# Expert stage of a gated attention block: second choice of experts in single pieces, its weights a chunk later, down products of the last two groups two chunks later

## The chip, the cores and the metric

The kernel runs on one core of one Trainium2 chip. A core has a matrix engine (TensorE, PE in the rows; its weight loads PEld), VectorE (DVE), ScalarE (ACT), GpSimd (POOL) and SyncE (SP), which issues most DMA transfers here. The metric is the time of one execution in device microseconds (us).

## The reference, cut to what matters

Eight sequences of 256 tokens with 128 features go through 16-head attention with a distance bias, a gated residual, and then a layer of experts; only the last part is touched.

```python
scores = softmax(xf @ gate_w.T) + gate_b          # 16 experts in 4 groups
keep   = the 2 groups with the highest sum of their two best scores
idx    = top_k(scores of the kept groups, 2)      # two experts for each token
h      = silu(xf @ We1 + be1) * (xf @ We3 + be3)  # every expert, 64 wide
y      = sum over experts of combine[t, e] * (h @ We2 + be2)
z      = silu(xf @ ws1 + bs1) * (xf @ ws3 + bs3) @ ws2 + bs2   # shared expert
x      = x + tanh(g_ffn) * (y + z)
```

## The kernel before, in words

Each engine has its own instruction list, written out by hand, and the lists meet only in semaphores; an engine works strictly in its list's order, so a wait holds everything behind it. The attention stage ends near 140 us; the rest is the expert stage.

The expert stage computes all experts for all tokens. The 2048 tokens are 4 groups of 512 (g = 0 to 3). In a group two experts of 64 make one chunk of 128, so there are 8 routed chunks, and one chunk for the shared expert: 9 chunks a group, 36 chunks c in all. The shared chunk stands first in groups 0 to 2 and last in group 3. Group 2 is c = 18 to 26, group 3 is c = 27 to 35.

- `hidden(c)` on TensorE makes the two hidden sums with six products of 512 columns (L1385 to L1387). Even chunks use `bank_s`, odd ones `bank_t` and `bank_t2`, so `hidden(c)` must wait until `gated(c-2)` has read its bank.
- `gate(c)` on ScalarE (L1110) is the silu of one half; `gated(c)` on VectorE (L951) multiplies in the other half and writes `u`, one of 13 buffers.
- GpSimd (L557) multiplies `u` of a routed chunk by the routing weights `cb`, spread over partitions, into `hid`, one of 4 buffers. So the multiplication for the r-th routed chunk waits for the down product of the one four routed chunks earlier. A shared chunk has no such step.
- `down(c)` on TensorE (L1408) multiplies by the second weights and adds into the group's output bank; it shows as two matmul passes. The second down product of a group is preceded by one product for the bias (L1407).
- Once a group's nine down products are done: `y_evict` on ScalarE (L1122), `y_transposed` on TensorE (L1415, four transposes), `finish` on VectorE (L957), which adds the residual and writes the one buffer `outb` (shown as `w`, part of a weight tile), and the DMA `y_out` from it (L396). `finish(g)` waits until the DMA of group g-1 has left `outb`.

The routing weights come in two parts, one for groups 0 and 1, one for groups 2 and 3. `choose(1, piece)` on VectorE, pieces 0 to 7 (L743 to L816), computes the second part from the scores; the last instruction (L815) raises `cc_ready`. Then `weights_t(g)` on TensorE transposes them (L1363), `weights_out(g)` on ScalarE copies them out (L1116, L1117), and SyncE writes them to `combine_scratch` in memory (L400), reads them back spread over partitions in eight transfers of 256 KB (L408), and only then looks at its next order. SyncE's order is: weights of group 2, output of group 0, weights of group 3, output of groups 1, 2, 3.

TensorE, VectorE and ScalarE each walk a loop over t (`for t in range(DRAIN, CHUNKS + LAG)`, L975, L1134, L1435), whose turn t holds the work of chunk t plus what tables put there: `WEIGHTS_AT` (turns of `weights_t`), `OUT_AT` (turns of `y_transposed`; `finish` comes one turn later, behind `gated`), and the number of down products done through turn t:

```python
def downs_through(t):
    return DOWNS[t] if t < len(DOWNS) else min(t - LAG + 1, CHUNKS)
```

In a turn TensorE does `hidden(t)`, then a `weights_t` if due, then the down products due, then a `y_transposed` if due. Before the change, from turn 14 on, turn t holds `down(t - 5)`.

Of the kernel before, what the change touches and what calls it, by code (L numbers as in the profile page):

```python
# [78 lines left out]
U_BUFS = 13  # L79
H_BUFS = 4  # L80
CB_BUFS = 6
LAG = 5
DRAIN = 4
WEIGHTS_AT = (5, 6, 20, 21)
OUT_AT = (15, 23, 32)
DOWNS = (0,) * 4 + (1,) * 6 + (2, 4, 6, 8)
LOGITS_AT = (8, 9, 12, 13)
NB1 = 2 * CH + 1

# [71 lines left out]
def downs_through(t):  # L161

    return DOWNS[t] if t < len(DOWNS) else min(t - LAG + 1, CHUNKS)


def program(nc, x, ctx_in, g_xattn, g_ffn, gate_w, gate_b, We1, be1, We2, be2, We3, be3,
            ws1, bs1, ws2, bs2, ws3, bs3, const_in, masks_dram, out):
    ctx = ExitStack()
    with ctx:
# [392 lines left out]
        def _(dve):  # L562
# [83 lines left out]
            def tile_stats_2(group):  # L646

                first, last_b = STAT_GROUPS[group]
                dve.wait_ge(x1_ready, 2 * last_b)
                for t in range(TPB * first, TPB * last_b):  # L650
                    last = v.bn_stats(stats2[:, t, :], xs[:, t, :])
                last.then_inc(stat2_done, 1)

            def merge_stats_2(group):
                first, last_b = STAT_GROUPS[group]
                dve.wait_ge(stat2_done, group + 1)
                for t in range(TPB * first, TPB * last_b):
                    last = v.bn_aggr(mv2[:, t, :], stats2[:, t, :])
                last.then_inc(aggr2_done, 1)

            def variance_2(group):

                part = slice(TPB * STAT_GROUPS[group][0], TPB * STAT_GROUPS[group][1])
                dve.wait_ge(aggr2_done, group + 1)
                v.tensor_scalar(var2[:, part], mv2[:, part, 1], EPS, None, ALU.add).then_inc(var2_ready, 1)
# [6 lines left out]
            def shift_2(group):  # L672

                part = slice(TPB * STAT_GROUPS[group][0], TPB * STAT_GROUPS[group][1])
                dve.wait_ge(rstd2_ready, group + 1)
                v.scalar_tensor_tensor(shift2[:, part], mv2[:, part, 0], -1.0, rstd2[:, part], ALU.mult,
                                       ALU.mult).then_inc(shift2_ready, 1)

            def low(group):

                first, last_b = STAT_GROUPS[group]
                dve.wait_ge(xth_ready, group + 1)
                at = slice(SEQ * first, SEQ * last_b)
                v.tensor_tensor(xTl[:, at], xt_target(group), xTh[:, at].bitcast(F32),
                                ALU.subtract).then_inc(xtl_ready, 1)
# [8 lines left out]
            def softmax_start(part):  # L694

                n, past = part_tiles(part), 4 * part
                here = ps_logit_last if part else logit[:, :, :]
                if part == 0:
                    dve.wait_ge(logit_out, EARLY_LOGITS)
                else:  # L700
                    dve.wait_ge(logit_done, EARLY_LOGITS + len(LOGITS_AT))
                v.tensor_reduce(shift[:, n], here, AX_X, ALU.max, negate=True).then_inc(soft_step, 1)
                dve.wait_ge(soft_step, past + 1)
                v.tensor_tensor(shifted[:, n, :], here, shift[:, n].unsqueeze(2).to_broadcast([P, PT, E]),
                                ALU.add).then_inc(logit_ready, 1)
# [4 lines left out]
            def softmax_end(part):  # L710

                n, past = part_tiles(part), 4 * part
                dve.wait_ge(e_ready, part + 1)
                v.tensor_reduce(total[:, n], e_val[:, n, :], AX_X, ALU.add).then_inc(soft_step, 1)
                dve.wait_ge(soft_step, past + 2)
                v.reciprocal(inv[:, n], total[:, n]).then_inc(soft_step, 1)
                dve.wait_ge(soft_step, past + 3)
                v.tensor_tensor(p_val[:, n, :], e_val[:, n, :], inv[:, n].unsqueeze(2).to_broadcast(all_e(part)),
                                ALU.mult).then_inc(soft_step, 1)
                dve.wait_ge(soft_step, past + 4)  # L720
                v.tensor_tensor(biased[:, n, :], p_val[:, n, :], gateb[:, :].unsqueeze(1).to_broadcast(all_e(part)),
                                ALU.add).then_inc(soft_done, 1)
# [121 lines left out]
            def unit_pair_out(ob, oj):  # L844

                m = 2 * ob + oj // 2
                dve.wait_ge(ot_done, UPB * ob + oj + 1)
                v.reciprocal(rsum[:, :, :], o[:, :, :, DH]).then_inc(recip_done, 1)
                dve.wait_ge(recip_done, m + 1)
                wait(dve, x1_ready, m - 1)  # L850
                if m == 0:
                    dve.wait_ge(tg_ready, 1)
                v.scalar_tensor_tensor(onorm[:, oj // 2, :, :].rearrange("p n (h d) -> p (n h) d", d=DH),  # L853
                                       o[:, :, :, 0:DH].rearrange("p n h d -> p (n h) d"), tg[:, 0:1],
                                       rsum[:, :, :].rearrange("p n h -> p (n h)").unsqueeze(2).to_broadcast(
                                           [P, 2 * TPB * HPU, DH]), ALU.mult, ALU.mult).then_inc(o_read, 1)
# [83 lines left out]
            def gated(c):  # L940
                k, slot = expert_of(c), c % SLOTS
                sums = ps_h[sums_of(c)][1]
                old = c - U_BUFS
                if old >= 0:
                    if expert_of(old) == RCH:
                        dve.wait_ge(w2_done, old + 1)
                    else:
                        dve.wait_ge(hid_done, routed_before(old) + 1)
                dve.wait_ge(h3_done, c + 1)
                dve.wait_ge(silu_done, c + 1)  # L950
                v.scalar_tensor_tensor(u[:, c % U_BUFS, :], sums, bcol[:, CH + k:CH + k + 1],  # L951
                                       s1[:, slot, :], ALU.add, ALU.mult).then_inc(u_done, 1)

            def finish(g):
                dve.wait_ge(yt_done, g + 1)
                wait(dve, out_sent, 16 * g)
                v.scalar_tensor_tensor(outb, ps_yt.rearrange("p (n d) -> p n d", n=GT), tg[:, 1:2],  # L957
                                       xs[:, GT * g:GT * (g + 1), :], ALU.mult, ALU.add).then_inc(out_ready, 1)
# [15 lines left out]
            unit_pair_out(B - 1, 3)  # L974
            for t in range(DRAIN, CHUNKS + LAG):  # L975
                if t < CHUNKS:
                    gated(t)
                if t == 5:
                    tile_stats_2(EARLY)
                    merge_stats_2(EARLY)  # L980
                    variance_2(EARLY)
                if t == 6:
                    shift_2(EARLY)
                if t == 8:
                    low(EARLY - 1)
                if t == 11:
                    low(EARLY)
                if t == 13:
                    softmax_start(1)
                    softmax_end(1)  # L990
                if 14 <= t < 18:
                    choose(1, t - 14)
                if t in (18, 19):
                    choose(1, 2 * t - 32)
                    choose(1, 2 * t - 31)
                if t - 1 in OUT_AT:
                    finish(OUT_AT.index(t - 1))
            finish(NG - 1)
# [3 lines left out]
        def _(act):  # L1002
# [103 lines left out]
            def gate(c):  # L1106
                k, slot = expert_of(c), c % SLOTS
                act.wait_ge(h1_done, c + 1)
                wait(act, u_done, c - SLOTS + 1)
                s.activation(s1[:, slot, :], ps_h[sums_of(c)][0], ACT.Silu, bias=bcol[:, k:k + 1]).then_inc(silu_done, 1)  # L1110
# [21 lines left out]
            for c in range(1, DRAIN):  # L1132
                gate(c)
            for t in range(DRAIN, CHUNKS + LAG):  # L1134
                if t < CHUNKS:
# [8 lines left out]
                if t == 13:  # L1144
                    softmax_exp(1)
                if t in WEIGHTS_AT:
                    weights_out(WEIGHTS_AT.index(t))
                for g in range(NG):
# [5 lines left out]
        def _(pe):  # L1154
# [279 lines left out]
            hidden(3)  # L1434
            for t in range(DRAIN, CHUNKS + LAG):  # L1435
                if t < CHUNKS:
# [5 lines left out]
                if t in LOGITS_AT:  # L1442
                    late_logits(LOGITS_AT.index(t))
                if t in WEIGHTS_AT:
                    weights_t(WEIGHTS_AT.index(t))
                for d in range(downs_through(t - 1), downs_through(t)):
                    down(d)
                if t in OUT_AT:
                    y_transposed(OUT_AT.index(t))
            y_transposed(NG - 1)  # L1450
# [22 lines left out]
```

## Time and profile before

| what | us |
|---|---|
| median of 3 runs (237.04 to 238.23) | 237.23 |
| the profiled execution, its own time | 237.65 |
| its span, first to last instruction | 235.9 |
| TensorE busy in the span | 212.9 (90%) |
| VectorE busy | 170.9 (72%) |
| ScalarE busy | 141.5 (60%) |
| GpSimd busy | 115.4 (49%) |

All rows come from the one profiled execution; its times count from the first instruction. Its own time is 1.75 us more than its span and 0.42 us more than the median. Busy shares are averages over stages with different limits, so what matters is read from single waits and from the order of instructions at a place.

### The profile page before, as it was taken

The numbers are of one execution on the slowest core, as the hardware profiler recorded it, in microseconds if no ns is written. First come the engines' busy times: TensorE is split into PE (matmuls) and PEld (weight loads), VectorE is DVE, ScalarE is ACT, GpSimd is POOL, SyncE is SP. The second block draws the span as 40 slices with busy tenths as digits, with TensorE's granted clock in tenths as the row PEclk, the third lists the DMA queues.
The fourth block names the chain that finished last, engine by engine and source line by source line (L and its number), as shares of the span: only waits on it lengthen the run. The fifth ranks groups of instructions, "written<-read, shape, count | busy, mean of one in ns | idle before, by whom it ended". The sixth has DMA issues, their size and how long they took to land.

```text
span 235.9 us, 6341 instructions
## 1 busy us (share of the span) xinstructions
PE 212.9 (90%) x2411; PEld 141.3 (60%) x2413; DVE 170.9 (72%) x416; ACT 141.5 (60%) x224; POOL 115.4 (49%) x185
## 2 busy tenths in 40 slices
PE   8668799999999999998988999999999698899992
PEld 2235566666676666666665667776666365566651
DVE  6997799999999899998899597633699822333421
ACT  3225799889878798788697683842732262234211
POOL 1674356577766576755212200178745005855540
PEclk9999999999999999999999999999999999999998
DMA  6990000000000000000000000395910049596001
GB/s 193 268 264 12 4 0 7 6 3 3 4 0 3 3 3 4 0 4 4 3 3 0 3 3 0 89 232 139 232 35 0 0 97 224 133 227 134 19 26 44
DMA packets 17097, 14.30 MB, mean 61 GB/s; under 512 B 5018, under 2 KB 12781, under 8 KB 17069
## 3 DMA queue, kind: packets, MB, share of 16 engines
q1 hardware_dynamic: 16774, 13.48, 24.3%
q8 instruction: 19, 0.31, 0.6%
q10 hardware_dynamic: 294, 0.44, 0.5%
q14 instruction: 10, 0.07, 0.1%
HBM read 12.73 MB, written 1.18 MB: 59 GB/s over the span
## 4 chain that ended last, share of the span: by engine, by line
PE 48%; DVE 31%; issue 7%; DMA 5%; ACT 4%; SPq 1%; POOL 1%; DVEq 0%; ACTq 0%; POOLq 0%
DVE negmax L631 14%; PE bank_av L1408 5%; PE bank_st L1408 4%; PE bank_av L1235 4%; DMA cb<-combine_scratch 3%; PE bank_s L1167 3%; PE bank_t L1385 3%; PE bank_t L1180 3%; PE bank_t L1387 2%; PE bank_t L1386 2%; PE bank_t L1208 2%; PE bank_s L1385 2%; PE bank_s L1387 2%; PE bank_s L1386 2%; DVE q2T L624 2%
## 5 line engine op out<-in xcount | busy, mean ns | idle before, releaser
L631 DVE TENSOR_REDUCE negmax<-bank_s 128x6 f32<-128x768 f32 x64 | 60.8, 950 | 5.9 <-PE bank_s L1196 5.1
L1026 ACT ACTIVATE prob<-bank_st 128x768 f32<-128x768 f32 x64 | 52.1, 814 | 11.5 <-PE bank_st L1224 10.1
L557 POOL TENSOR_TENSOR hid<-u,cb 128x512 f32<-128x512 f32 x32 | 40.6, 1282 | 37.4 <-DMA cb<-combine_scratch 19.8
L1020 ACT COPY qkT<-bank_t 128x1024 bf16<-128x1024 bf16 x32 | 32.3, 1008 | 7.1 <-PE bank_t L1180 7.1
L1167 PE MATMUL bank_s<-maskb 64*128 64x128 bf16 x256 | 18.4, 219 | 11.2 <-DVE negmax L631 9.5
L951 DVE SCALAR_TENSOR_TENSOR u<-bank_t,bcol,s 128x512 f32<-128x512 f32 x18 | 13.5, 749 | 20.6 <-ACT s L1110 17.6
L1110 ACT ACTIVATE s<-bank_t,bcol 128x512 f32<-128x512 f32 x18 | 12.4, 687 | 24.7 <-PE bank_t L1387 24.7
L476 POOL TENSOR_SCALAR qcat<-negmax 128x8 bf16<-128x8 f32 x28 | 6.5, 234 | 35.8 <-DVE negmax L638 35.8
L1167 PEld LDWEIGHTS bank_s<-maskb 64*128 64x128 bf16 x256 | 8.3, 94 | 25.4 <-issue 23.0
L1110 ACT ACTIVATE s<-bank_s,bcol 128x512 f32<-128x512 f32 x17 | 11.7, 687 | 18.9 <-PE bank_s L1387 18.8
L951 DVE SCALAR_TENSOR_TENSOR u<-bank_s,bcol,s 128x512 f32<-128x512 f32 x17 | 12.7, 748 | 13.1 <-ACT s L1110 7.5
L1385 PE MATMUL bank_t<-xTh,w13h 128*128 128x512 f32 x36 | 19.6, 544 | 1.0 <-DVE u L951 1.0
L1235 PE MATMUL bank_av<-prob,vcat 128*32 128x256 f32 x256 | 20.4, 391 | 0.1
L1167 PE MATMUL bank_st<-maskb 64*128 64x128 bf16 x256 | 18.1, 216 | 0.4 <-ACT prob L1026 0.4
L1385 PE MATMUL bank_s<-xTh,w13h 128*128 128x512 f32 x34 | 18.0, 530 | 0.0
L1180 PE MATMUL bank_t<-identb,qcat 128*128 128x128 bf16 x128 | 16.3, 222 | 1.9 <-DVE qcat L613 1.9
L1220 PE MATMUL bank_st<-q2T,qkT 53*128 53x256 bf16 x128 | 17.9, 270 | 0.0
L1196 PE MATMUL bank_s<-qkT 51*128 51x256 bf16 x128 | 17.9, 267 | 0.0
L1040 ACT COPY avT<-bank_av 128x256 f32<-128x256 f32 x32 | 12.0, 374 | 8.1 <-PE bank_av L1239 7.7
L495 POOL TENSOR_TENSOR xs<-onorm,xs 128x128 f32<-128x128 f32 x16 | 7.3, 456 | 19.3 <-DVE onorm L853 18.8
L1408 PE MATMUL bank_av<-hid,w 128*128 128x512 f32 x32 | 16.0, 597 | 0.0
L1180 PE MATMUL bank_t<-identb,kcat 128*128 128x128 bf16 x128 | 15.9, 219 | 0.0
(184 smaller groups left out, 528.1 us busy)
## 6 DMA issues: line engine op xcount, KB each, us to landing
cb<-combine_scratch SPq DMA_DIRECT2D x32, 256.0 KB, 5.8
w<-We_in SPq DMA_DIRECT2D x3, 512.0 KB, 3.9
y_out<-w SPq DMA_DIRECT2D x4, 256.0 KB, 4.6
xs<-x_in SPq DMA_DIRECT2D x1, 896.0 KB, 7.0
cs<-ctx_in SPq DMA_DIRECT2D x1, 896.0 KB, 9.7
maskf<-masks_in ACTq DMA_DIRECT2D x1, 320.0 KB, 4.0
w<-ws_in SPq DMA_DIRECT2D x3, 64.0 KB, 3.7
xs<-x_in SPq DMA_DIRECT2D x1, 128.0 KB, 3.0
```

Of the source, the lines that this page charges most:

```text
L557: g.tensor_tensor(hid[:, r % H_BUFS, :], u[:, c % U_BUFS, :], cb[:, part % CB_BUFS, r % CB_STEP, :], ALU.mult).then_inc(hid_done, 1)
L631: v.tensor_reduce(negmax[:, j % 2, 2 * a:2 * a + 2, :], bank_s[:, :, 0:3 * P].rearrange("p h (n s) -> p h n s", s=P), AX_X, ALU.max, negat ...
L951: v.scalar_tensor_tensor(u[:, c % U_BUFS, :], sums, bcol[:, CH + k:CH + k + 1], s1[:, slot, :], ALU.add, ALU.mult).then_inc(u_done, 1)
L1020: s.copy(qkT[:, j, :, :], ps_t).then_inc(qk_ready, 1)
L1026: s.activation(prob[:, j % 2, 2 * a:2 * a + 2, :], bank_st[:, :, 0:3 * P], ACT.Exp).then_inc(exp_done, 1)
L1110: s.activation(s1[:, slot, :], ps_h[sums_of(c)][0], ACT.Silu, bias=bcol[:, k:k + 1]).then_inc(silu_done, 1)
L1167: mm(blocks, spread[rows, :], edge[rows, :].unsqueeze(1).to_broadcast([ROWS, 2, ROWS]), start=part == 0, stop=False, skip_group_check=True)
L1180: last = transpose(ps_t[:, a, at:at + P], cat[:, odd, t, HPU * j + 2 * a:HPU * j + 2 * a + 2, :] .rearrange("p h r -> p (h r)"), identb[:, :])
L1196: last = mm(bank_s[:, p, P:3 * P], qkT[rows, j, a, P:SEQ], qkT[rows, j, a, SEQ:2 * SEQ], start=False, stop=True, skip_group_check=True)
L1235: mm(bank_av[h * QUAD:(h + 1) * QUAD, 0, 0:SEQ], vcat[:, odd, 0, HPU * j + h, :], prob[:, j % 2, h, 0:SEQ], start=True, stop=False, skip_g ...
L1385: mm(target, w13h[:, m, k, :], xTh[:, tokens], start=True, stop=False)
L1408: mm(ps_y[g % 2], w2[:, k, :], source, start=i == 0, stop=i == CH - 1).then_inc(w2_done, 1)
```

## The change

Pieces 4 to 7 of the second choice, which stood in pairs in turns 18 and 19, stand in turns 18, 19 and 20. `weights_t` and `weights_out` of groups 2 and 3 move from turns 20 and 21 to 21 and 22. `DOWNS` is written out to turn 23 and `LAG` grows from 5 to 7: through turn 22 turn t still holds `down(t - 5)`, turns 23 and 24 hold none, and from turn 25 on turn t holds `down(t - 7)`. So `down(18)` to `down(35)` come two turns later. The output of group 2 moves from turn 32 to 34; the output of group 1 stays at turn 23.

```diff
-LAG = 5
+LAG = 7
 DRAIN = 4
-WEIGHTS_AT = (5, 6, 20, 21)
-OUT_AT = (15, 23, 32)
-DOWNS = (0,) * 4 + (1,) * 6 + (2, 4, 6, 8)
+WEIGHTS_AT = (5, 6, 21, 22)
+OUT_AT = (15, 23, 34)
+DOWNS = (0,) * 4 + (1,) * 6 + (2, 4, 6, 8) + tuple(range(10, 19)) + (18,)
...
-                if 14 <= t < 18:
+                if 14 <= t < 21:
                     choose(1, t - 14)
-                if t in (18, 19):
-                    choose(1, 2 * t - 32)
-                    choose(1, 2 * t - 31)
+                if t == 20:
+                    choose(1, 7)
```

On VectorE, from the end of piece 4 (L790, L791) through piece 5 (L794 to L799) to the start of piece 6 (L802); `u<-bank_t` is `gated(19)`, `u<-bank_s` is `gated(20)`. One piece of the difference:

```order
 L790 TENSOR_TENSOR choice<-choice,wide 128x128
 L791 SCALAR_TENSOR_TENSOR choice<-choice 128x128
+L951 SCALAR_TENSOR_TENSOR u<-bank_t,bcol,s 128x512
 L794 TENSOR_REDUCE best<-choice 128x8
 L796 TENSOR_TENSOR choice<-choice,best 128x128
 L799 TENSOR_TENSOR choice<-choice,cst 128x128
-L951 SCALAR_TENSOR_TENSOR u<-bank_t,bcol,s 128x512
+L951 SCALAR_TENSOR_TENSOR u<-bank_s,bcol,s 128x512
 L802 TENSOR_REDUCE first_of<-choice 128x8
 L804 TENSOR_TENSOR choice<-first_of,cst 128x128
```

`gated(19)` now stands ahead of piece 5 instead of behind it, and `gated(20)`, which stood behind the whole choice, ahead of piece 6.

On TensorE, from the last product of `hidden(20)` to the first transposes of weights (L1363), before (the `bank_t` and `bank_t2` rows are `hidden(21)`):

```order
L1387 MATMUL bank_s<-xTh,w13l 128x512
L1363 MATMUL bank_st<-cst,ccat 64x128 x4
L1408 MATMUL bank_st<-hid,w2 128x512
L1385 MATMUL bank_t<-xTh,w13h 128x512
L1386 MATMUL bank_t<-xTl,w13h 128x512
```

And now, where every line number of TensorE is one smaller:

```order
L1386 MATMUL bank_s<-xTh,w13l 128x512
L1407 MATMUL bank_st<-hid,w2 128x512
L1384 MATMUL bank_t<-xTh,w13h 128x512
...
L1386 MATMUL bank_t2<-xTh,w13l 128x512
L1362 MATMUL bank_st<-cst,ccat 64x128 x4
L1407 MATMUL bank_st<-hid,w2 128x512
```

A down product and a whole `hidden` now stand ahead of the transposes that wait for the choice.

On TensorE, turns 23 to 27, before (`bank_av<-u,w2` is `down(18)`, L1415 the transposes of group 1's output, L1407 the bias product, `bank_av<-hid,w2` behind it `down(19)` and `down(20)`; each `hidden` is cut to its first row):

```order
L1408 MATMUL bank_av<-u,w2 128x512
L1415 MATMUL bank_ot<-cst,w13 128x128 x4
L1385 MATMUL bank_s<-xTh,w13h 128x512
...
L1407 MATMUL bank_av<-cT,be2r 128x512
L1408 MATMUL bank_av<-hid,w2 128x512
L1385 MATMUL bank_t<-xTh,w13h 128x512
...
L1408 MATMUL bank_av<-hid,w2 128x512
```

And now, from the same transposes on:

```order
L1414 MATMUL bank_ot<-cst,w13 128x128 x4
L1384 MATMUL bank_s<-xTh,w13h 128x512
...
L1384 MATMUL bank_t<-xTh,w13h 128x512
...
L1407 MATMUL bank_av<-u,w2 128x512
L1384 MATMUL bank_s<-xTh,w13h 128x512
...
L1406 MATMUL bank_av<-cT,be2r 128x512
L1407 MATMUL bank_av<-hid,w2 128x512
L1384 MATMUL bank_t<-xTh,w13h 128x512
```

Ahead of the last row here, `hidden(27)`, there now stand two down products fewer than before. On VectorE `finish(1)` keeps its place between `gated(24)` and `gated(25)`, and SyncE's list is the same.

## Rows read from the trace of the kernel before

In rows of waits the columns are engine, line, what it waited for, us in total, times, longest. In a timeline they are start, duration, engine, line, operation, tiles, count, and in brackets the idle time before it and what ended it; a matmul's duration includes a modelled end, so its cost is read from start to start. In a chain they are start, us, what. In a table of stretches they are the stretch, its length, busy us of PE, PEld, DVE, ACT, POOL with counts, the granted clock of TensorE (1.00 is full), the share of the DMA engines and GB/s.

**Rows 1.** Waits of TensorE between 175 and 210 us, all of them

```profile
PE bank_st L1363 <- DVE ccat L815: 2.0, 1, 2.0
PE bank_t L1385 <- DVE u L951: 1.0, 1, 1.0
PE bank_av L1407 <- POOL hid L557: 0.7, 1, 0.7
```

**Rows 2.** Timeline of TensorE, turns 20 to 22

```profile
185.06 0.40 PE L1387 MATMUL bank_s<-xTh,w13l 128*128 128x512 f32 x1
187.45 0.63 PE L1363 MATMUL bank_st<-cst,ccat 128*64 128x128 f32 x4 [2.00 <-DVE ccat L815]
...
192.86 1.02 PE L1408 MATMUL bank_st<-hid,w 128*128 128x512 f32 x2
```

**Rows 3.** Timeline of VectorE through the end of the second choice

```profile
183.65 0.28 DVE L791 SCALAR_TENSOR_TENSOR choice<-choice 128x128 f32<-128x128 f32 x1
...
184.82 0.74 DVE L951 SCALAR_TENSOR_TENSOR u<-bank_t,bcol,s 128x512 f32<-128x512 f32 x1
185.49 0.27 DVE L802 TENSOR_REDUCE first_of<-choice 128x8 f32<-128x128 f32 x1
...
187.10 0.29 DVE L815 TENSOR_TENSOR ccat<-ccat 128x128 fp32r<-128x128 f32 x1
```

**Rows 4.** Timeline of SyncE's queue: weights of group 2, output of group 0

```profile
190.76 5.86 SPq L408 DMA_DIRECT2D cb<-combine_scratch  x8
196.67 0.60 SPq L396 DMA_DIRECT2D y_out<-w  x1
```

**Rows 5.** Timeline of VectorE around the finish of group 1

```profile
204.07 0.75 DVE L957 SCALAR_TENSOR_TENSOR w<-bank_ot,tg,xs 128x512 f32<-128x512 f32 x1 [5.19 <-DMA y_out<-w]
204.74 0.74 DVE L951 SCALAR_TENSOR_TENSOR u<-bank_t,bcol,s 128x512 f32<-128x512 f32 x1
```

**Rows 6.** Timeline of TensorE, turns 24 to 27

```profile
198.63 0.50 PE L1407 MATMUL bank_av<-cT,be2r 128*128 128x512 f32 x1 [0.65 <-POOL hid L557]
198.97 1.02 PE L1408 MATMUL bank_av<-hid,w 128*128 128x512 f32 x2
...
203.48 1.02 PE L1408 MATMUL bank_av<-hid,w 128*128 128x512 f32 x2
205.54 0.50 PE L1385 MATMUL bank_t<-xTh,w13h 128*128 128x512 f32 x1 [1.04 <-DVE u L951]
```

**Rows 7.** Timeline of GpSimd: first multiplications of group 2, the last of all

```profile
197.30 7.45 POOL L557 TENSOR_TENSOR hid<-u,cb 128x512 f32<-128x512 f32 x6 [14.04 <-DMA cb<-combine_scratch]
...
226.94 1.26 POOL L557 TENSOR_TENSOR hid<-u,cb 128x512 f32<-128x512 f32 x1 [0.97 <-DVE u L951]
```

**Rows 8.** The instructions of L396, the four output transfers: issue to landing

```profile
DMA to landing us min/median/max: 2.2/4.6/7.3
```

**Rows 9.** Stretches: transfers in flight, a gap early on, the end

```profile
193.00:202.50 9.50, 8.85 (x34) 5.63 (x33) 2.25 (x3) 2.81 (x5) 5.20 (x5) 1.00 1.04 230
8.10:10.00 1.90, 0.00 (x0) 0.02 (x1) 1.83 (x4) 0.23 (x2) 1.45 (x3) 1.00 1.21 291
234.00:234.50 0.50, 0.00 (x0) 0.00 (x0) 0.00 (x0) 0.00 (x0) 0.00 (x0) 0.65 0.54 164
```

**Rows 10.** The chain that ended last, from turn 34 on

```profile
222.26 0.23 PE bank_s L1385
...
223.66 0.86 PE bank_st L1408 x2
...
225.91 5.16 PE bank_st L1408 x12
...
231.10 0.70 ACT w L1122
...
231.84 0.67 PE bank_ot L1415 x4
```

**Rows 11.** Warm-up products that touch the first 5 us: min/median/max ns, first and last start

```profile
L1295 PE MATMUL bank_av<-warm x10: 608/634/634, 1.2 to 5.0; 128*128 128x512 bf16 x10
```

## The prediction

> **What bounds the kernel now.** I read the waits of TensorE first, because TensorE is busy for 90% of the span, and within the stage that changes. Between 175 and 210 us it waits three times [rows 1]: 2.0 us for the end of the second choice, 0.7 us for the first multiplication of group 2, 1.0 us for a `gated`. After them it runs without a gap to the last output: a `hidden` takes 222.26 to 223.66 = 1.40 us, a down product 0.86 us, and the chain from turn 34 to 231.1 us is TensorE alone [rows 10]. So time is only won or lost at the three waits, at new ones, and at the tail; moving products about costs nothing by itself, as their sum stays.
>
> The second thing to see is what ends the third wait. `gated(25)` comes late because `finish(1)` stands ahead of it on VectorE and waits 5.19 us, until 204.07, for the DMA that carries group 0's output out of the shared buffer [rows 5]. That transfer is issued at 196.67, behind the eight weight transfers of group 2 [rows 4], and takes 7.3 us, the longest of the four outputs [rows 8], since the DMA engines are full from 193 to 202.5 us [rows 9]. So its landing hangs on when the weights of group 2 start, that is, on the end of the second choice, and not on TensorE. Before the change this hurts little: TensorE still has products to do until 204.34 (the last down product starts at 203.48) [rows 6].
>
> **The change part by part.** *The choice.* Up to the end of piece 4 (183.65 + 0.28) both kernels do the same. From there VectorE works without a pause to L815, which ends at 187.39 [rows 3]. Now `gated(20)` stands inside that stretch too. A `gated` in this row costs 184.82 to 185.49 = 0.67 us [rows 3]; so the choice ends 0.67 us later, at 188.06. Can `gated(20)` itself be late there? Its last product ends at 185.06 + 0.40 = 185.46 [rows 2]; with the `gated(19)` that is now ahead of piece 5, VectorE comes to it at about 185.5. It fits, barely, so I take 0.67. The bounds are nothing (were VectorE to find a gap) and one whole turn, 1.40 + 0.86 = 2.26 us.
>
> *The wait for the choice.* Before, TensorE could have gone on at 185.06 + 0.23 = 185.29 and went on at 187.45 [rows 2]. Now `down(15)` (0.86) and `hidden(21)` (1.40) come first, to 187.55, and the transposes start at 187.45 + 0.67 = 188.12. From the transposes to the end of `down(17)`, the end of turn 22, was 187.45 to 192.86 + 0.86 = 193.72, which is 6.27 us; without the two that are already done it is 4.01. So turn 22 ends at 192.13 instead of 193.72: 1.59 us won.
>
> *The wait for the first multiplication.* Before, `hidden(23)`, `down(18)`, the transposes of an output and `hidden(24)` took from 193.72 to 198.63 - 0.65 = 197.98 [rows 6]: 4.26 us. Now two more `hidden` precede the bias product: 192.13 + 4.26 + 2 x 1.40 = 199.19. The multiplication moves with the weights, 197.30 [rows 7] to 197.97, and the bias product from 198.63 to 199.30. The wait shrinks to about 0.1 us, and `down(19)` ends at 198.97 + 0.86 + 0.67 = 200.50.
>
> *The wait for `gated(25)`.* SyncE's list is the same and everything in it starts 0.67 us later, the output of group 0 too. `finish(1)` starts at 204.74 and `hidden(27)`, which needs `gated(25)`, at 205.54 + 0.67 = 206.21. TensorE is ready for it at 200.50, with two down products fewer behind it. It stands for 5.7 us, where it stood 1.2. What was won in the first two waits is lost in the third: it cannot end sooner than the output transfer lets it.
>
> *From there to the end.* Before, 205.54 to 231.10 was 25.56 us of unbroken TensorE work [rows 6, 10]. Now the same work and the two deferred down products remain: 206.21 + 25.56 + 2 x 0.86 = 233.49, against 231.10. **That is 2.39 us more.** For this, the added down products at the end must not wait either. With four `hid` buffers the multiplication for chunk 34 starts after `down(30)`. Counted from the end of `hidden(35)`, `down(30)` now ends at 3 x 0.86 = 2.58. The multiplications for chunks 32, 33 and 34 can start from `down(28)`, 0.86 + 0.33, and take 1.26 each [rows 7]: the last ends at 4.97, and `down(34)` wants it at 6 x 0.86 = 5.16. It fits; were it missed, it would cost some tenths. The last eviction, transposes and transfer follow as before.
>
> *The clock.* A stand of 5.7 us is longer than any that TensorE has in the middle of this trace. A gap of 1.9 us, from 8.1 to 10.0, left the granted clock at 1.00; at the end, after the stream of products stops at 231.10 and four transposes run until 232.51 [rows 10], it falls from 1.00 to 0.50 within 234.0 to 234.5 (mean 0.65) [rows 9], which is from 2.4 to 1.2 GHz, some 3 us after the stream. So I expect it to fall here. What it costs on the way back: in the warm-up the products take (5.0 - 1.2) / 9 = 0.42 us each until 5.0 us [rows 11], though they are of the same 512 columns that take 0.23 us later [rows 10]; that is 3.8 us at the lower clock, in which 3.8 x (1 - 0.23 / 0.42) = 1.7 us of work is not done. Since TensorE is the bound after the gap, all of it shows. Bounds: nothing, if the clock holds, and half as long again as in the warm-up, 2.6 us (an estimate); I take 1.7, since the gap is nearer to the end's 3 us than to the 1.9 us, and past both.
>
> The page "TensorE: Matmul & The Clock Gate" of the Trainium skill, in its section "Why this matters for your kernels", asks for no long idle gaps between bursts of matmuls, as the clock then goes back to half. It speaks against this change, which makes three short gaps into one long one; by it the sum is 4.1 us, without it 2.4 us, and the fall at the end of this trace agrees with it.
>
> **Sum.** 2.39 + 1.7 = 4.1 us against the profiled execution: 237.65 becomes 241.7, a span of 235.9 becomes 240.0. That execution lies 0.42 us above the median of the three runs, so on the median it is 237.23 + 4.1 = **241.3 us**.
>
> **The rivals.**
> *The clock holds* through the gap: 237.23 + 2.4 = 239.6 us. For it speaks only that the gap from 8.1 to 10.0 did no harm; that one is a third as long.
> *The output of group 0 lands sooner* (the other side). Everything lost hangs on the 7.3 us of that transfer. If it took the 4.6 us of the median [rows 8], `hidden(27)` would start 2.7 us sooner, the gap would be 3.0 us, and the time 237.23 + 2.4 - 2.7 = 236.9; with the shortest, 2.2 us, 234.5. It turns into a gain from a landing time of 7.3 - 2.4 = 4.9 us down. Against it: the shortest is the last output, which travels alone, and this one still goes behind the same eight transfers in the same queue, with the engines full [rows 4, 9].
> *The choice ends later than I think.* If `gated(20)` or its silu held up VectorE, the weights, the output and `hidden(27)` would all be later by the same amount; at the bound, 2.26 in place of 0.67, the time is 1.6 us longer, 242.9 with the clock's fall. The near fit at 185.5 speaks for some tenths, not for more.
> *The change works as its first part does*, and the third wait does not grow: then 1.59 us and the rest of the three waits are won and the time is near 234. This needs the rival with the short transfer, or `gated(25)` ahead of `finish(1)`; the order of VectorE shows it behind.
>
> **How the numbers follow.** The forecast, gap and fallen clock: 0.64, 241.3 us. The clock holds: 0.20, 239.6. The transfer lands sooner: 0.10, half of it a gain, half near no change. The choice much later: 0.06, near 242.9. I take 0.5% (1.2 us) as about what a measurement of this kernel can tell from no change. Then slower has 0.64 + 0.20 + 0.06 = 0.90, same 0.05, faster 0.05. The range takes in the held clock below (239.6 less 0.4 for the run to run spread) and the upper bound of the clock above (237.23 + 2.4 + 2.6 and 0.2 for a late `gated(20)`): 239.2 to 242.4 us. It leaves out the short transfer and the very late choice.
>
> **What would show it.** In the profile after: the wait of L1362 for the choice near 0.6 us instead of 2.0; L815 ending near 188.1; the first multiplication of group 2 near 198.0; `finish(1)` starting near 204.7 after a wait of about 8 us for the output transfer; TensorE without a matmul from about 200.5 to 206.2; the granted clock at 0.50 in that gap and for some microseconds after it, with products 0.43 us apart; seven down products after the last `hidden`; the last of them ending near 235.2. I am wrong if `finish(1)` starts before 202, or if GpSimd or VectorE, not TensorE, turn out to end the waits after 207 us.

## The result and the profile after

The changed kernel takes 241.13 us (median of 6 runs, 240.41 to 242.37) against 237.12 us before (median of 6, 236.48 to 238.23): the ratio is 1.0177 with a 95% interval of 1.0139 to 1.0214. The forecast was 241.3 us. The profiled execution took 242.29 us with a span of 240.4 us, 4.64 and 4.5 us more than that of before.

Line numbers of TensorE and ScalarE are one smaller than before. The waits of TensorE from 175 to 212 us, all of them (engine, line, what it waited for, us, times, longest), which answer to [rows 1]:

```profile
PE bank_t L1384 <- DVE u L951: 4.8, 1, 4.8
PE bank_st L1362 <- DVE ccat L815: 0.5, 1, 0.5
```

Of three waits the first went from 2.0 to 0.5 us, the second is gone, and the third grew from 1.0 to 4.8 us. Why it grew stands in VectorE's timeline (start, duration, what; in brackets the idle time before it and what ended it), answering to [rows 3, 5]:

```profile
184.67 0.28 DVE L791 SCALAR_TENSOR_TENSOR choice<-choice 128x128 f32<-128x128 f32 x1
...
186.63 0.75 DVE L951 SCALAR_TENSOR_TENSOR u<-bank_s,bcol,s 128x512 f32<-128x512 f32 x1 [0.17 <-ACT s L1109]
...
188.91 0.29 DVE L815 TENSOR_TENSOR ccat<-ccat 128x128 fp32r<-128x128 f32 x1
...
204.78 0.75 DVE L957 SCALAR_TENSOR_TENSOR w<-bank_ot,tg,xs 128x512 f32<-128x512 f32 x1 [7.19 <-DMA y_out<-w]
205.44 0.74 DVE L951 SCALAR_TENSOR_TENSOR u<-bank_t,bcol,s 128x512 f32<-128x512 f32 x1
```

`finish(1)` waits 7.19 us for the transfer of group 0's output, and `gated(25)` stands behind it. TensorE meanwhile, with the clock that comes with it (stretch, length, busy us and counts of PE, PEld, DVE, ACT, POOL, granted clock, DMA share, GB/s), answering to [rows 6, 9]:

```profile
200.40 1.02 PE L1407 MATMUL bank_av<-hid,w 128*128 128x512 f32 x2
206.24 0.80 PE L1384 MATMUL bank_t<-xTh,w13h 128*128 128x512 f32 x1 [4.82 <-DVE u L951]
206.83 0.63 PE L1385 MATMUL bank_t<-xTl,w13h 128*128 128x512 f32 x1
207.26 0.63 PE L1386 MATMUL bank_t<-xTh,w13l 128*128 128x512 f32 x1
...
210.98 0.39 PE L1385 MATMUL bank_s<-xTl,w13h 128*128 128x512 f32 x1
211.21 0.39 PE L1386 MATMUL bank_s<-xTh,w13l 128*128 128x512 f32 x1
```

```profile
203.50:204.00 0.50, 0.00 (x0) 0.00 (x0) 0.00 (x0) 0.00 (x0) 0.28 (x1) 0.99 0.89 271
204.00:204.50 0.50, 0.00 (x0) 0.00 (x0) 0.00 (x0) 0.00 (x0) 0.00 (x0) 0.50 0.13 39
206.20:210.80 4.60, 4.56 (x9) 2.95 (x10) 1.39 (x2) 0.69 (x1) 0.00 (x0) 0.50 1.01 225
210.80:213.00 2.20, 2.20 (x10) 1.45 (x8) 0.54 (x1) 0.69 (x1) 1.29 (x1) 1.00 1.06 224
```

TensorE has its last product before the gap done at 200.40 + 0.86 = 201.26. The clock falls from 1.00 to 0.50, from 2.4 to 1.2 GHz, at 204.0, while nothing runs; the work begins again at 206.24, its products start 0.43 us apart (206.83, 207.26), and only from 210.8 on are they 0.23 us apart again (210.98, 211.21). The end of the chain (start, us, what), answering to [rows 10]:

```profile
228.75 6.88 PE bank_st L1407 x16
235.65 0.70 ACT w L1121
```

Eight down products, 16 passes, now follow the last `hidden` and take 6.88 us without a pause: the tail does not wait for GpSimd.

One more thing has to be seen before numbers are compared. VectorE starts the last instruction of piece 4 of the choice at 184.67 here and 183.65 before [rows 3], 1.02 us later at a point up to which both kernels are the same. The stretch from 16 to 20 us, in the attention stage, shows it, first in the kernel after, then in the one before:

```profile
16.00:20.00 4.00, 3.78 (x29) 1.98 (x30) 1.97 (x6) 1.01 (x1) 2.21 (x4) 0.57 0.43 127
```

```profile
16.00:20.00 4.00, 2.99 (x38) 1.74 (x40) 3.23 (x8) 1.01 (x1) 2.45 (x4) 1.00 0.47 131
```

The clock fell there too in this execution, to 0.57 in the mean. That is no work of the change: nothing that runs there differs, and the profile of the sixth experiment, which has no part of the change, shows such an early fall as well (0.50 from 11 to 14 us). So 1.02 us of the 4.64 are this execution's. The profiled execution before is no clean measure either: it lies 0.53 us above its median, and in the profiles of the third and the seventh experiment, which have no early fall either, the same instruction starts at 183.15 and 183.31, not at 183.65. So the median is the better measure.

### The profile page after: what moved, and what is told of

Its sections match the earlier page's. It is cut to its first block, busy times and chain, and to the rows that moved or that the text cites. A ratio compares the mean times of both kernels' runs of the same rounds, so it can differ in the third digit from the quotient of the medians.

```text
span 240.4 us, 6343 instructions
## 1 busy us (share of the span) xinstructions
PE 216.6 (90%) x2413; PEld 143.4 (60%) x2413; DVE 170.6 (71%) x416; ACT 141.3 (59%) x224; POOL 115.0 (48%) x185
## 4 chain that ended last, share of the span: by engine, by line
PE 55%; DVE 26%; issue 6%; DMA 5%; ACT 4%; SPq 2%; POOL 1%; DVEq 0%; ACTq 0%; POOLq 0%
DVE negmax L631 13%; PE bank_av L1407 6%; PE bank_st L1407 5%; PE bank_av L1234 4%; PE bank_s L1166 3%; PE bank_t L1384 3%; PE bank_t L1179 3%; DMA y_out<-w 3%; PE bank_t L1385 3%; PE bank_t L1386 3%; PE bank_s L1384 3%; PE bank_s L1386 2%; PE bank_s L1385 2%; PE bank_t L1207 2%; SPq L408 2%
## 5 line engine op out<-in xcount | busy, mean ns | idle before, releaser
L1384 PE MATMUL bank_s<-xTh,w13h 128*128 128x512 f32 x34 | 18.5, 543 | 0.0
L1407 PE MATMUL bank_av<-hid,w 128*128 128x512 f32 x32 | 16.9, 626 | 0.0
```

The source lines that it names most:

```text
L1384: mm(target, w13h[:, m, k, :], xTh[:, tokens], start=True, stop=False)
L1407: mm(ps_y[g % 2], w2[:, k, :], source, start=i == 0, stop=i == CH - 1).then_inc(w2_done, 1)
```

## The experiments

Each ratio is to the kernel before, run on the same chip: its median was 237.12 us beside the first four experiments and 237.27 us beside the other four. All experiments bear on one theory: the loss comes from `finish(1)`, which waits on VectorE for a transfer that stands behind the weights of group 2 in SyncE's queue, and from TensorE's clock, which falls in the gap that this makes. Its main rival: putting off the down products costs by itself.

**Finish of group 1 four turns later**, in the changed kernel:

```diff
-OUT_AT = (15, 23, 34)
+OUT_AT = (15, 27, 34)
```

Expected: 

> The changed kernel with the output of group 1 moved from turn 23 to turn 27, so that its finish on VectorE stands behind gated(28) instead of gated(24). Theory (the finish waits for group 0's output transfer and holds up gated(25), TensorE stands about 5 us and its clock falls): the third wait goes, the clock stays up, about 233.9 us, 3.3 below the kernel before and some 7 below the changed one. Rival (putting the down products off by two turns costs by itself, through the four hid buffers or a longer tail): stays at 238 or more.

Measured: 234.27 us (ratio 0.9869, 0.9799 to 0.9938); the four runs were 233.53, 233.65, 234.89 and 236.21. The waits of TensorE from 170 to 240 us and the finish on VectorE:

```profile
PE bank_ot L1414 <- ACT w L1121: 0.8, 1, 0.8
PE bank_st L1362 <- DVE ccat L815: 0.5, 1, 0.5
```

```profile
204.43 0.74 DVE L957 SCALAR_TENSOR_TENSOR w<-bank_ot,tg,xs 128x512 f32<-128x512 f32 x1
```

The finish runs at almost the same time as in the changed kernel, 204.43, but now behind `gated(28)` and without a wait, and the 4.8 us are gone. The rival falls: with the same put-off products the kernel is 6.9 us faster than the changed one, and even the slowest of the four runs is 4.2 us below the fastest of the changed kernel's.

**Output of group 0 ahead of the weights of group 2**, in the changed kernel:

```diff
-            send_weights(2)
             send_out(0)
+            send_weights(2)
```

Expected: 

> The changed kernel with SyncE's order changed: the output of group 0 is sent ahead of the weights of group 2 instead of behind them. Theory (what holds VectorE is the place of that transfer behind eight weight transfers): it lands near 182, the finish of group 1 waits for nothing, about 233.8 us. Rival (the transfer is slow by itself, or the finish is held by something else): within 1 us of the changed kernel, 241.

Measured: 233.57 us (0.983, 0.9786 to 0.9873), 3.5 us below the kernel before and the fastest of all. SyncE's queue:

```profile
179.55 0.41 SPq L396 DMA_DIRECT2D y_out<-w  x1
189.94 0.31 SPq L400 DMA_DIRECT2D combine_scratch<-prob  x1
191.50 5.31 SPq L408 DMA_DIRECT2D cb<-combine_scratch  x8
```

The transfer leaves at 179.55 instead of 197.73, and the weights start no later for it, since SyncE would only have waited for ScalarE. `finish(1)` then runs at 196.44 without a wait. So it is the place in the queue that holds VectorE, and not the size of the transfer.

**The first part of the change alone** (choice and weights; `LAG`, `DOWNS` and the last output as before):

```diff
-WEIGHTS_AT = (5, 6, 20, 21)
+WEIGHTS_AT = (5, 6, 21, 22)
...
-                if 14 <= t < 18:
+                if 14 <= t < 21:
```

Expected: 

> Only the first part of the change: choice in single pieces and weights of groups 2 and 3 a turn later, the down products as before. Theory: the choice ends 0.7 to 0.8 us later, so do the weights, the output transfer and hidden(27); TensorE wins 1.5 us at the first wait and gives it back at the second, where it waits about 3 us for the first multiplication; no gap is long enough for the clock; 237.8 to 238.0 us. Rival (the later weights are what costs the 4 us): 240 or more.

Measured: 237.38 us (1.0016, 0.9988 to 1.0045), no difference from before. The waits of TensorE:

```profile
PE bank_t L1384 <- DVE u L951: 1.4, 1, 1.4
PE bank_av L1406 <- POOL hid L557: 1.3, 1, 1.3
...
PE bank_st L1362 <- DVE ccat L815: 0.5, 1, 0.5
```

Of the 1.5 us won at the choice 1.0 come back as longer waits at the other two: 3.2 us in all against 3.7 in [rows 1]. This profile is the fastest of its ten executions, 236.70 us, so the 0.5 us left over are not seen in the median. I had expected 0.4 to 0.6 us more; the second wait is 1.3 and not 3 us, as the first multiplication starts 196.03 - 191.05 = 4.98 us after the first weights are issued and not 197.30 - 190.76 = 6.54 as before. The later weights are not what costs.

**Extra products in the gap**, in the changed kernel, into a bank that nothing uses there; they compute nothing of the result:

```diff
+                if t == 27:
+                    pe.wait_ge(ct_ready, 2 * NG)
+                    for _ in range(20):
+                        mm(bank_st[:, 1, :], warm[:, 0:P], warm[:, :], start=True, stop=True)
                 if t < CHUNKS:
                     hidden(t)
```

Expected: 

> The changed kernel with 20 extra bf16 products of 512 columns on TensorE ahead of hidden(27), in the gap, into a bank that is free there; their results are used by nothing. Theory: they fill 4.3 of the 5.0 us of the gap, the granted clock stays at 1.00, and 2.0 us come back: about 239.1 us. Rival (the clock after the gap costs nothing because another engine is the bound there): 241, or more by what the products add.

Measured: 239.12 us (1.0078, 1.005 to 1.0107), 2.0 us below the changed kernel. The waits of TensorE that are left in the gap, and the clock over it and after it:

```profile
PE bank_t L1384 <- DVE u L951: 0.7, 1, 0.7
```

```profile
200.00:206.00 6.00, 5.31 (x25) 2.59 (x23) 2.07 (x3) 0.00 (x0) 2.59 (x3) 1.00 0.59 152
206.00:211.00 5.00, 5.00 (x19) 3.41 (x19) 1.50 (x2) 1.83 (x3) 2.31 (x2) 1.00 1.07 231
```

`hidden(27)` starts at 205.03, no sooner for the extra work (the last instruction of piece 4 starts 1.40 us earlier here than in the profile after, and 206.24 - 1.40 = 204.84), but the clock stays at 1.00. So 2.0 us of the loss are the clock. The other 2.0 us (239.12 against 237.12) are there without it: `hidden(27)` waits for the same transfer, and two more down products, 1.72 us, stand behind it.

**The second part of the change alone** (down products two turns later, choice and weights as before):

```diff
-LAG = 5
+LAG = 7
...
-OUT_AT = (15, 23, 32)
-DOWNS = (0,) * 4 + (1,) * 6 + (2, 4, 6, 8)
+OUT_AT = (15, 23, 34)
+DOWNS = (0,) * 4 + (1,) * 6 + (2, 4, 6, 8) + tuple(range(10, 19)) + (18,)
```

Expected: 

> Only the second part of the change: down products two turns later and the output of group 2 in turn 34; choice and weights as before. Theory: the wait for the choice stays at 2.0 us, the wait for the first multiplication goes, TensorE reaches hidden(27) some 2.4 to 3.4 us ahead of gated(25), and the two put-off products (1.7 us) come on top at the end: 238.0 to 238.8 us if the clock holds in that gap, up to 240 if it falls. Rival (putting the products off helps by itself, as the first wait it removes is 0.7 us): 236.4.

Measured: 239.69 us (1.0101, 1.0049 to 1.0152). The four runs were 238.90 and 238.96, with a mean granted clock of 1.00, and 240.42 and 241.68, with 0.979 and 0.983; the last is the profiled one, which had an early fall too, from 16 to 20 us. Besides 2.0 us for the choice it has this wait, with the stretches behind it:

```profile
PE bank_t L1385 <- DVE u L951: 3.2, 1, 3.2
```

```profile
206.20:207.70 1.50, 1.50 (x6) 1.27 (x7) 0.60 (x1) 0.50 (x1) 0.00 (x0) 0.96 0.79 244
207.70:211.00 3.30, 3.30 (x7) 1.89 (x6) 0.75 (x1) 0.18 (x1) 1.13 (x1) 0.50 1.06 225
```

Without a fall it takes 238.9 us, 0.1 more than the 238.8 expected at the top for that case. So with the output transfer in its place the second part loses alone. With the first part the gap grows from 3.2 to 4.8 us, but by no more than the choice's wait shrinks. As long as the clock holds, both parts together lose no more than the second alone: the runs of the fourth experiment with a mean clock of 0.998 or more took 238.35 to 239.11 us. What comes on top with the first part goes with the fall: the mean clock is 0.974 to 0.993 in all six runs of the changed kernel, and 1.00 in two of the four here.

**The same place in the queue with the other combinations.** The edit of the second experiment was put into the kernel before, into the first part alone and into the second part alone.

Expected, kernel before: 

> The kernel before with SyncE's order changed alone: the output of group 0 ahead of the weights of group 2. Theory: the third wait (1.0 us) goes, the first two stay; 235.9 to 236.6 us. Rival (with the old order of products the place of the transfer does not matter): 237.1.

Measured: 236.03 us (0.9949, 0.9927 to 0.9971), so the place in the queue costs the kernel before 237.27 - 236.03 = 1.2 us. The number is in the expected range, but not for a clean reason: six of the twelve runs took 235.44 to 235.84 and the other six 236.23 to 236.83, and the median lies between the two lots. In the profiled execution, of the slower lot, the third wait is gone, but so is the second: TensorE waits 2.0 us for the choice and resumes, and then the clock falls to 0.50 from about 188.1 to 191.6, so that TensorE comes to the first multiplication too late to wait for it. Its products start 0.43 us apart meanwhile:

```profile
187.06 0.63 PE L1363 MATMUL bank_st<-cst,ccat 128*64 128x128 f32 x4 [1.99 <-DVE ccat L815]
...
189.05 0.63 PE L1386 MATMUL bank_t<-xTl,w13h 128*128 128x512 f32 x1
189.48 0.63 PE L1387 MATMUL bank_t<-xTh,w13l 128*128 128x512 f32 x1
```

Expected, first part: 

> First part of the change (choice and weights, down products as before) with the output of group 0 ahead of the weights of group 2. Theory: of the three waits of the first part alone (0.5 for the choice, 1.3 for the first multiplication, 1.4 for gated(25)) the last one goes: 236.0 us, 2.4 above the kernel with all three edits, because the first multiplication is waited for. Rival (the put-off down products are worth nothing): 233.6, as with all three.

Measured: 235.35 us (0.9914, 0.9884 to 0.9945), a little below. Its waits:

```profile
PE bank_av L1406 <- POOL hid L557: 1.2, 1, 1.2
...
PE bank_st L1362 <- DVE ccat L815: 0.5, 1, 0.5
```

Expected, second part: 

> Second part of the change (down products two turns later, choice and weights as before) with the output of group 0 ahead of the weights of group 2. Theory: only the wait for the choice (2.0 us) is left; 235.0 us, 1.4 above the kernel with all three edits. Rival (the put-off products cost in the tail or through the four hid buffers): 236.5 or more.

Measured: 235.77 us (0.9924, 0.99 to 0.9948), 0.8 above the number, though below the rival's 236.5. The five of its ten runs with a mean clock of 0.995 or more took 234.99 to 235.40, the other five 236.14 to 236.90, and the profiled one of these shows an early fall, from about 16.5 to 20 us, with the last instruction of piece 4 at 184.35; so the surplus goes with the clock. Ahead of the tail TensorE waits 2.0 us for the choice in it and for nothing else:

```profile
PE bank_st L1363 <- DVE ccat L815: 2.0, 1, 2.0
```

Together: with the output sent early, the first part alone is worth 236.03 - 235.35 = 0.7 us, the second 0.3 us, both 236.03 - 233.57 = 2.5 us. The intervals of the single parts overlap with that of no part, and these medians mix runs with and without a fall. The runs with a mean clock of 0.998 or more took 235.59 to 235.78 us with no part, 235.22 to 235.37 with the first, 235.11 to 235.40 with the second and 233.49 to 233.62 with both: some 0.4, 0.4 and 2.1 us. Each part shortens or removes one wait and, alone, leaves the other. With the output sent late, the same edits are worth -0.3 (no difference by its interval), -2.4 and -4.0 us.

## Why the prediction was right

The place, the mechanism and the sign held, step by step: the first wait shrank, the second went, the third grew because `finish(1)` holds `gated(25)`; the tail did not wait; the clock fell. The measured 4.0 us of the medians stand against 4.1 us. One sign that I had named was miscounted: eight down products follow the last `hidden` and not seven, as `down(28)` stands in its turn. The terms were less exact than their sum. In the profiled execution the last down product ends 235.65 - 231.10 = 4.55 us later than before, and that is made of:

| term | forecast | profile after |
|---|---|---|
| lateness ahead of the change, by the early fall | none | 1.02 |
| `hidden(27)` later, without that | 0.67 | 0.70 - 1.02 = -0.32 |
| two put-off down products | 1.72 | 1.72 |
| products at the lower clock after the gap | 1.7 | 4.55 - 0.70 - 1.72 = 2.13 |
| sum | 4.1 | 4.55 |

**The output transfer was the mis-sized term**, by 1.0 us. I let everything behind the choice move by its 0.67 us. The choice did end later by 188.91 - 187.10 - 1.02 = 0.79 us (`gated(20)` waited 0.17 us for its silu, the near fit that I had named). But SyncE's eight weight transfers took less time to issue, 5.12 us instead of 5.86 [rows 4]:

```profile
192.57 5.12 SPq L408 DMA_DIRECT2D cb<-combine_scratch  x8
197.73 0.60 SPq L396 DMA_DIRECT2D y_out<-w  x1
```

and the output was there 204.78 - 197.73 = 7.05 us after its issue instead of 204.07 - 196.67 = 7.40: 0.79 - 0.74 - 0.35 = -0.30. So the gap was 206.24 - 201.26 = 5.0 us and not 5.7, and `finish(1)` waited 7.2 and not 8 us.

**The clock** cost 2.1 us in the profile and 2.0 us by the experiment with the extra products, against 1.7: the lower clock lasted 4.6 us into the work, not the 3.8 us of the warm-up. The Trainium skill, in "TensorE: Matmul & The Clock Gate", section "HAM oscillation — how this bites in real kernels", describes this pattern, bursts of products that wait for a transfer in between and begin the next burst at half clock. The trace agrees with it, 0.50 from 204.0 to 210.8, and so does the experiment that fills the gap and keeps 1.00. In the profile of the second part alone, though, the next burst began at 1.00 and the clock fell 1.4 us into it.

The rivals: the clock did not hold; the transfer landed a little sooner, far from the 4.9 us at which the sign would have turned; the choice was later by 0.1 us more; the third wait grew, so the change did not work as its first part. The one row that spoke for a held clock, 1.00 after the gap from 8.1 to 10.0 us [rows 9], was one execution's luck: in the profiles of the first, the fourth and the sixth experiment the clock fell within 1 us of the end of the gap at the same place, though TensorE's wait there was 1.96 and 1.88 us in two of them and 2.62 us only in the first.

The near hit of the total is in part luck. Two misses of opposite sign, -1.0 and +0.4 us, nearly cancel, and the profiled pair without the early fall would differ by 4.64 - 1.02 = 3.6 us. That the medians differ by 4.0 us goes with the 0.53 us by which the profiled execution before lies above its own median.

## What to carry to other kernels

Removing the waits at the head of a chain is worth only as much as the next wait allows: here the next one ended by a transfer whose time hung on a queue, not on TensorE, so being ready sooner only meant waiting longer, with less work put aside to fill the time. Look for an instruction that waits for a transfer while others stand behind it on its engine, and ask where that transfer stands in its own queue; moving one line there made a change that lost 4.0 us into one that won 3.5. Two edits that each remove one of two waits in a row should be judged together.

## What the runs showed of the hardware that was not expected

The clock can fall after the work has begun again: in the second part alone TensorE stood 3.2 us, resumed at 206.20, and the clock fell at about 207.6, to rise near 211; two of the four runs have a mean clock of 1.00, so it can hardly have fallen there. In the profile of the sixth experiment TensorE stood 2.0 us, resumed at 187.06, and the clock was at 0.50 from about 188.1 to 191.6; the profiles before and of the fifth and the eighth experiment have the same stand of 2.0 us and no fall behind it.

In six of the ten profiles it also fell early on, with and without the change. In three of them (first, fourth, sixth experiment) it fell from about 10.7 to 14 us and cost nothing that can be seen: the last instruction of piece 4 starts at 183.20 to 183.28 there, and at 183.15 to 183.65 in the four profiles without an early fall. In the other three (after, fifth, eighth) it fell from about 16 to 20 us, and that instruction starts at 184.35 to 184.77, 0.7 to 1.6 us later.

One of the eight weight transfers of group 2 took 1.32 to 1.70 us to issue, instead of 0.6, in all four profiles with the old choice (the longest of the eight: 1.34, 1.70, 1.55, 1.32 us), and at most 0.79 us in all six with the new one. This is the 0.74 us of the mis-sized term. No experiment here tells why; it stays open.
